# GpSimd's split of the projection's weights, and its bias sums, wait for the first norm's features

## The chip, the cores and the metric

The kernel runs on one core of a Trainium2 chip. The metric is the device time of one execution in microseconds, as the median of the runs shown; less is better.

## What is computed

A one-block vision tower on 1024 tokens (4 images of 256 patches, 64 pixels each): distances of each patch to 512 code blocks, then an attention with ReLU features, then a two-layer network with sign weights. Each of the last two reads a normalized input and is added to the stream. Cut to what matters:

```python
def reference(x, blocks, w_qkv, w_proj, b_proj, up_weight, down_weight, up_scale, down_scale, output_scale):
    h = mean_square_distance(blocks, x)                 # (4, 256, 512)
    # attention on layernorm(h)
    qkv = layernorm(h) @ w_qkv.T
    q, k, v = relu(q), relu(k), v                       # 16 heads of 32
    vk = einsum('bhen,bhdn->bhed', pad_one(v), k)
    out = einsum('bhed,bhdn->bhen', vk, q)
    out = out[:, :, :-1] / (out[:, :, -1:] + 1e-15)
    h = h + out @ w_proj.T + b_proj
    # network on layernorm(h)
    hidden = relu((layernorm(h) @ sign(up_weight).T) * up_scale)
    return h + (hidden @ sign(down_weight).T) * down_scale * output_scale
```

## The kernel before

The 1024 tokens are 8 tiles of 128 (`TT` = 8); the first four are one chunk (`TPC` = 4), and each image has two tiles (`TPB` = 2). All five engines run one program each, written out by hand, and meet by semaphores; an engine works its instructions strictly in order. Most products on TensorE are made from two halves of a number, a rounded one (`_hi`) and the rest (`_lo`), in three products. ScalarE writes the high halves, VectorE or GpSimd the low ones by a subtraction.

The work before and around the change, by engine:

- SyncE issues all loads at the start, among them `wp_raw` (the projection's weights, L257) and `bp_b` (its bias, L256). The weights of the network follow when their place in SBUF is free (L266 and L271; L271 waits for the fourth `VK` and for all `kq` splits of GpSimd).
- TensorE makes the distances tile by tile (L809, L810) and the centred weights `M` 0 to 2 (`centred`, L786 to L794), and then follows a list, `pe_order`: `kq` 0 to 3, `M` 1 and 2, `kq` 4 and 5, `G` 0, `kq` 6 and 7, `G` 1, `kq` 8 and 9, `VK` 0, `kq` 10 and 11, `VK` 1, `kq` 12, `out` 0, `kq` 13, `G` 2, `out` 1, `aT` 0, `kq` 14 and 15, `G` 3 and so on to `proj` and to the network. `kq` are the k and q tiles, `G` the sums of features over k, `VK` the products with v, `out` the attention's numerator and denominator, `aT` a transpose, `proj` the projection. `kq` 4 waits for copies that ScalarE makes (`m_dup`), `G` 0 for `xa_done`.
- VectorE takes the statistics of the first norm (L601 to L606) as the tiles come, then in `features()` (L608 to L620) the reciprocal root of the variance of all 8 tiles, as instructions on 128 x 8 values (L553 to L557, L613), and the features `xa` (L615 to L618). `m_low(1)` (L594) makes the low half that ScalarE's copies to `mb` and `ma` (L409, L410) wait for. Two low halves of k (L666) later, `feature_halves()` (L622 to L625) writes `xa_hi` and `xa_lo`, and the second of these increments `xa_done`.
- ScalarE copies tiles out of PSUM. For `kq` 8 to 15 it writes, after the high half (L454), the whole tile into `kq_full` (L460), which has two buffers, and for `i >= 10` it first waits until GpSimd has split the tile two before (`kq_plo`). TensorE's `kq` 12 and 13 wait for these copies (`kq_copy`, L850).
- GpSimd sets constants, splits the weights of the projection into `wp_hi` and `wp_lo` (L340 to L343), adds the bias to the first four tiles (`add_bias`, L346 to L351), and then splits `kq` 8 to 15 (L359), `vk` and the transposed tiles as they come. VectorE waits for `wp_lo` ahead of `out` 0 (L688), TensorE ahead of `proj` 0 (L942); the sum after `proj` waits for the bias (L711).

```python
            pool.wait_ge(ld_wp, 16)
            nc.gpsimd.tensor_scalar(wp_hi[:], wp_raw[:], 1.0, 0.0, ALU.mult, ALU.add).then_inc(wph_done, 1)
```

Of the kernel before, what the change touches and what calls it, by code (L numbers as in the profile page):

```python
# [29 lines left out]
def vit_tower(nc, uf_t, uf_tok, blocks, blocks_t, w_qkv, w_proj, b_proj, w_up, w_down, up_scale, down_scale,  # L30
# [12 lines left out]
    with ExitStack() as ctx:  # L43
# [8 lines left out]
        def sem(name):  # L52
            return ctx.enter_context(nc.semaphore(name))
# [7 lines left out]
            ("k_again", [P, 2, 4, C], f32), ("g_hi", [P, 2, C], f32r), ("g_lo", [P, 2, C], f32r),  # L61
            ("blk", [P, CT, PIX], f32), ("uft", [P, TT, PIX], f32), ("sq_junk", [P, TT, PIX], f32))
        _, _, kq_full = early(("k_too", [P, 2, 4, C], f32), ("g_too", [P, 4, C], f32), ("kq_full", [P, 2, C], f32))
        dn_raw = sb("dn_raw", [P, ST, C])
        q0_hi, q0_lo = early(("q0_hi", [P, CT, CH], f32r), ("q0_lo", [P, CT, CH], f32r))
# [62 lines left out]
        ve1_done, sd1_done, xa_done = sem("ve1_done"), sem("sd1_done"), sem("xa_done")  # L128
# [155 lines left out]
        def _(pool):  # L284
# [53 lines left out]
                pool.wait_ge(mask_set, 2 * h + 2)  # L338

            pool.wait_ge(ld_wp, 16)  # L340
            nc.gpsimd.tensor_scalar(wp_hi[:], wp_raw[:], 1.0, 0.0, ALU.mult, ALU.add).then_inc(wph_done, 1)
            pool.wait_ge(wph_done, 1)
            nc.gpsimd.tensor_tensor(wp_lo[:], wp_raw[:], wp_hi[:].bitcast(f32), ALU.subtract).then_inc(wpl_done, 1)  # L343
# [698 lines left out]
```

## Time and profile before

| | us |
|---|---|
| median of 3 runs | 222.17 |
| lowest and highest run | 221.9 and 224.56 |
| span of the profiled execution | 223.0 |
| TensorE busy in it | 202.3 |
| VectorE busy in it | 127.5 |
| ScalarE busy in it | 100.8 |
| GpSimd busy in it | 57.8 |

The profile is of one execution. Its span goes from the first to the last instruction; no other time of that execution is given. Times inside it are microseconds from the span's start. PE is TensorE (PEld its weight loads), DVE VectorE, ACT ScalarE, POOL GpSimd, SP SyncE; L341 is line 341 of the kernel. "PEclk" is TensorE's granted clock as a share of 2.4 GHz. A group with x4 has four instructions in a row. TensorE's instructions overlap, so their lengths add up to more than the time they take.

### The profile page before, as it was taken

How to read it: one execution, taken by the hardware profiler on the slowest of the kernel's cores; microseconds unless marked ns; L12 is line 12 of the kernel's file. 1: busy time of each engine (PE TensorE's matmuls, PEld its weight loads, DVE VectorE, ACT ScalarE, POOL GpSimd, SP SyncE). 2: the span in 40 equal slices, each digit the busy share in tenths (PEclk: the TensorE clock that was granted, in tenths of full speed). 3: DMA queues.
4: the chain of work that ended last, by engine and by line, in shares of the span. 5: the costliest groups of instructions: out<-in, count | busy, mean ns of one | idle time of the engine just before them, and what ended most of it. 6: DMA issues, size and time to landing. Idle time of an engine off the chain costs nothing.

```text
span 223.0 us, 2821 instructions
## 1 busy us (share of the span) xinstructions
PE 202.3 (91%) x954; PEld 163.4 (73%) x954; DVE 127.5 (57%) x240; ACT 100.8 (45%) x184; POOL 57.8 (26%) x67
## 2 busy tenths in 40 slices
PE   7789607999999859999999999999999999999991
PEld 7355205878988749887888878888888888888870
DVE  6588999576768886652645535332375242423265
ACT  5266404797128316262461626453636353544520
POOL 5274960286325392002020030000054000000022
PEclk9999965999999976999999999999999999999997
DMA  5995099000000199000000000000022000000005
GB/s 146 302 387 178 9 390 356 1 1 0 4 0 0 34 363 368 37 0 0 4 0 0 0 3 0 0 0 0 0 94 94 4 0 0 0 0 0 0 0 188
DMA packets 9115, 16.53 MB, mean 74 GB/s; under 512 B 1296, under 2 KB 1296, under 8 KB 9104
## 3 DMA queue, kind: packets, MB, share of 16 engines
q1 hardware_dynamic: 9104, 16.39, 21.1%
q8 instruction: 6, 0.10, 0.2%
q14 instruction: 5, 0.04, 0.1%
HBM read 14.30 MB, written 2.10 MB: 74 GB/s over the span
## 4 chain that ended last, share of the span: by engine, by line
PE 74%; DVE 14%; ACT 3%; DMA 3%; issue 2%; SPq 2%; POOL 0%; ACTq 0%; POOLq 0%
PE ps L818 27%; PE ps L833 24%; PE ps L952 6%; PE ps L917 4%; PE ps L937 3%; PE ps L878 3%; DMA uft<-uf_tok 3%; DVE t L554 2%; PE ps L894 2%; PE ps L865 1%; DVE t L725 1%; DVE st L601 1%; PE ps L866 1%; DVE x L732 1%; DVE h_sb L765 1%
## 5 line engine op out<-in xcount | busy, mean ns | idle before, releaser
L818 PE MATMUL ps<-x2t_hi,up_sgn 128*128 128x512 f32 (+1 forms) x136 | 53.2, 392 | 0.0
L818 PE MATMUL ps<-x2t_lo,up_sgn 128*128 128x512 f32 (+1 forms) x136 | 52.4, 387 | 0.0
L833 PE MATMUL ps<-dn_sgn,hid_hi 128*128 128x512 f32 x120 | 47.0, 392 | 0.0
L833 PE MATMUL ps<-dn_sgn,hid_lo 128*128 128x512 f32 x120 | 46.7, 389 | 0.0
L634 DVE CAST hid_hi<-hid 128x512 fp32r<-128x512 f32 x31 | 13.9, 448 | 56.8 <-ACT hid L433 56.7
L433 ACT ACTIVATE hid<-ps,us 128x512 f32<-128x512 f32 x32 | 22.0, 688 | 50.7 <-PE ps L818 50.6
L818 PEld LDWEIGHTS ps<-x2t_hi,up_sgn 128*128 128x128 f32 x136 | 27.1, 199 | 4.5
L818 PEld LDWEIGHTS ps<-x2t_lo,up_sgn 128*128 128x128 f32 x136 | 27.0, 199 | 4.6
L378 POOL TENSOR_TENSOR h_sb<-scaled,h_sb 128x512 f32<-128x512 f32 x6 | 7.8, 1329 | 79.6 <-DVE scaled L646 79.6
L833 PEld LDWEIGHTS ps<-dn_sgn,hid_lo 128*128 128x128 f32 x120 | 22.5, 188 | 4.6
L833 PEld LDWEIGHTS ps<-dn_sgn,hid_hi 128*128 128x128 f32 x120 | 22.5, 188 | 4.6
L636 DVE TENSOR_TENSOR hid_lo<-hid,hid_hi 128x512 fp32r<-128x512 f32 x31 | 22.4, 724 | 1.1
L426 ACT ACTIVATE up_sgn<-up_raw 128x512 fp32r<-128x512 f32 (+1 forms) x32 | 19.8, 623 | 0.0
L368 POOL TENSOR_TENSOR x2t_lo<-t_copy,x2t_hi 128x512 fp32r<-128x512 f32 x6 | 7.7, 1292 | 46.1 <-ACT t_copy L483 46.1
L429 ACT ACTIVATE dn_sgn<-dn_raw 128x512 fp32r<-128x512 f32 (+1 forms) x31 | 19.3, 623 | 0.0
L952 PE MATMUL ps<-wp_hi,at_hi 128*128 128x512 f32 x32 | 13.0, 406 | 0.0
L792 PE MATMUL ps<-w_sb,bc 128*128 128x512 f32 x24 | 11.2, 598 | 1.6 <-DMA w_sb<-w_qkv 1.6
L952 PE MATMUL ps<-wp_hi,at_lo 128*128 128x512 f32 x32 | 12.5, 391 | 0.0
L952 PE MATMUL ps<-wp_lo,at_hi 128*128 128x512 f32 x32 | 12.5, 390 | 0.0
L498 ACT ACTIVATE sd<-mv,eps 128x1 f32<-128x1 f32 x8 | 2.4, 295 | 22.3 <-DVE mv L716 22.3
L865 PE MATMUL ps<-u,ma 128*128 128x512 f32 x8 | 4.2, 530 | 8.6 <-ACT ma L410 8.6
L712 DVE TENSOR_TENSOR h_sb<-ps,h_sb 128x512 f32<-128x512 f32 x8 | 5.5, 688 | 10.3 <-PE ps L952 10.3
(158 smaller groups left out, 350.3 us busy)
## 6 DMA issues: line engine op xcount, KB each, us to landing
up_raw<-w_up SPq DMA_DIRECT2D x4, 1024.0 KB, 8.4
w_sb<-w_qkv SPq DMA_DIRECT2D x6, 512.0 KB, 7.6
dn_raw<-w_down SPq DMA_DIRECT2D x2, 1024.0 KB, 7.2
out<-h_sb SPq DMA_DIRECT2D x8, 256.0 KB, 2.0
dn_raw<-w_down SPq DMA_DIRECT2D x1, 1536.0 KB, 13.0
wp_raw<-w_proj SPq DMA_DIRECT2D x1, 1024.0 KB, 11.9
uf_raw<-uf_t SPq DMA_DIRECT2D x2, 256.0 KB, 5.3
dn_raw<-w_down SPq DMA_DIRECT2D x1, 512.0 KB, 3.1
```

The source lines that it names most:

```text
L368: nc.gpsimd.tensor_tensor(transposed(kind, i, 1), t_copy[:, n % 2, :].rearrange("p (g c) -> p g c", g=CT), transposed(kind, i, 0).bitcast( ...
L378: nc.gpsimd.tensor_tensor(h_sb[:, t, :], sums_of(t), h_sb[:, t, :], ALU.add).then_inc(fin_done, 1)
L426: nc.scalar.activation(up_sgn[:, step % 2], up_raw[:, :, bass.ds(c * P, P)], ACT.Sign).then_inc(upsgn_done, 1)
L429: nc.scalar.activation(dn_sgn[:, step % 2], dn_raw[:, c, :], ACT.Sign).then_inc(dnsgn_done, 1)
L433: nc.scalar.activation(hid[:, step % 2, :], ps[:, step % 2, :], ACT.Relu, scale=us[:, bass.ds(c, 1)]).then_inc(relu_done, 1)
L634: nc.vector.tensor_copy(hi, hid[:, slot, :]).then_inc(hidh_done, 1)
L636: nc.vector.tensor_tensor(lo, hid[:, slot, :], hi.bitcast(f32), ALU.subtract).then_inc(hidl_done, 1)
L792: last = mm(ps[:, 4 + i, :], bc[:, t, :], w_sb[:, t, col:col + C], start=(t == 0), stop=(t == CT - 1))
L818: last = mm(ps[:, step % 2, tokens], up_sgn[:, step % 2, t, :], x2t[chunk][part][:, t, tokens], start=(part == 0 and t == 0), stop=(part = ...
L833: last = mm(ps[:, acc_bank[chunk][i], :], half[:, step % 2, i * P:(i + 1) * P], dn_sgn[:, step % 2, :], start=(begin and part == 0), stop= ...
L917: last = mm(o[:, g // 2, g % 2, :], qs[i // TPC][a][:, g, (i % TPC) * P:(i % TPC + 1) * P], vks[b][:, b_i % 2, g, :], start=(j == 0), stop ...
L952: last = mm(ps[:, proj_bank(i), :], ats[a][:, i % 2, g, :], wps[b][:, g, :], start=(g == 0 and j == 0), stop=(g == CT - 1 and j == 2))
```

## The change

One wait more on GpSimd: ahead of the split of the projection's weights it also waits for `xa_done`, which VectorE's `feature_halves()` increments. Nothing else differs; the instructions behind the wait, and their order, are the same.

```diff
@@ -338,6 +338,7 @@
                 pool.wait_ge(mask_set, 2 * h + 2)
 
             pool.wait_ge(ld_wp, 16)
+            pool.wait_ge(xa_done, 1)
             nc.gpsimd.tensor_scalar(wp_hi[:], wp_raw[:], 1.0, 0.0, ALU.mult, ALU.add).then_inc(wph_done, 1)
             pool.wait_ge(wph_done, 1)
             nc.gpsimd.tensor_tensor(wp_lo[:], wp_raw[:], wp_hi[:].bitcast(f32), ALU.subtract).then_inc(wpl_done, 1)
```

## Rows read from the trace of the kernel before

**Rows 1.** Page: busy time and instructions of each engine; the last chain by engine.

```profile
PE 202.3 (91%) x954; PEld 163.4 (73%) x954; DVE 127.5 (57%) x240; ACT 100.8 (45%) x184; POOL 57.8 (26%) x67
...
PE 74%; DVE 14%; ACT 3%; DMA 3%; issue 2%; SPq 2%; POOL 0%; ACTq 0%; POOLq 0%
```

**Rows 2.** Chain that ended last, 20 to 47 us: start, length, engine, line.

```profile
33.88 0.60 ACT ma L410
...
45.88 0.49 ACT kq_full L460
```

**Rows 3.** Timeline of DVE, 19 to 36 us: start, length, line, out<-in, idle before.

```profile
20.63 1.44 DVE L606 TENSOR_SCALAR ve<-mv 128x8 f32<-128x8 f32 x1
22.35 0.20 DVE L553 RECIPROCAL y<-sd 128x8 f32<-128x8 f32 x1 [0.28 <-ACT sd L421]
22.59 4.09 DVE L554 TENSOR_TENSOR t<-y 128x8 f32<-128x8 f32 x1
...
30.36 1.18 DVE L613 TENSOR_TENSOR rr<-rs 128x8 f32<-128x8 f32 x1
31.58 0.69 DVE L615 TENSOR_TENSOR xa<-uft,rr 128x512 f32<-128x512 f32 x1
...
34.94 0.98 DVE L625 TENSOR_TENSOR xa_lo<-xa,xa_hi 128x784 fp32r<-128x784 f32 x1
```

**Rows 4.** Timeline of POOL, 20 to 57 us.

```profile
20.14 1.91 POOL L341 TENSOR_SCALAR wp_hi<-wp_raw 128x2048 fp32r<-128x2048 f32 x1 [3.13 <-DMA wp_raw<-w_proj]
22.13 4.52 POOL L343 TENSOR_TENSOR wp_lo<-wp_raw,wp_hi 128x2048 fp32r<-128x2048 f32 x1
26.61 4.91 POOL L349 TENSOR_TENSOR h_sb<-h_sb,bp_b 128x512 f32<-128x512 f32 x4
43.44 2.53 POOL L359 TENSOR_TENSOR k_lo<-kq_full,k_hi 128x512 fp32r<-128x512 f32 x2 [11.91 <-ACT kq_full L460]
...
49.07 2.85 POOL L359 TENSOR_TENSOR q_lo<-kq_full,q_hi 128x512 fp32r<-128x512 f32 x2
53.91 2.52 POOL L359 TENSOR_TENSOR q_lo<-kq_full,q_hi 128x512 fp32r<-128x512 f32 x2 [1.98 <-ACT kq_full L460]
```

**Rows 5.** Timeline of DVE, single instructions between 43 and 80 us.

```profile
44.01 0.71 DVE L678 TENSOR_TENSOR vk<-ps,mask 128x528 f32<-128x528 f32 x1 [0.90 <-PE ps L894]
...
48.06 1.48 DVE L683 TENSOR_TENSOR vk_lo<-vk,vk_hi 128x528 fp32r<-128x528 f32 x1 [0.71 <-ACT vk_hi L471]
...
64.62 0.33 DVE L724 SCALAR_TENSOR_TENSOR t<-mv,y 128x1 f32<-128x1 f32 x1
64.98 0.16 DVE L725 SCALAR_TENSOR_TENSOR t<-t,y 128x1 f32<-128x1 f32 x1
...
78.47 1.19 DVE L726 SCALAR_TENSOR_TENSOR rs<-t,y 128x1 f32<-128x1 f32 x1
```

**Rows 6.** Timeline of PE, single rows between 20 and 82 us.

```profile
22.46 3.60 PE L792 MATMUL ps<-w_sb,bc 128*128 128x512 f32 x8
34.62 0.76 PE L865 MATMUL ps<-u,ma 128*128 128x512 f32 x1 [8.56 <-ACT ma L410]
...
46.06 0.27 PE L894 MATMUL ps<-v_hi,g_lo 98*128 98x132 f32 x1
46.42 0.50 PE L865 MATMUL ps<-u,ma 128*128 128x512 f32 x1
...
81.29 1.09 PE L937 MATMUL ps<-ident,x 128*128 128x128 f32 x4 [2.69 <-DVE x L732]
```

**Rows 7.** Busy time by stretch: each engine's us (count), then PEclk, DMA, GB/s.

```profile
34.60:39.50 4.90, 4.88 (x12) 3.55 (x13) 4.27 (x7) 1.93 (x4) 0.00 (x0) 0.50 0.86 316
...
46.40:59.40 13.00, 12.98 (x93) 11.37 (x93) 9.37 (x21) 8.40 (x16) 7.99 (x7) 1.00 0.01 3
...
81.30:87.30 6.00, 6.00 (x29) 6.00 (x30) 3.55 (x9) 2.33 (x5) 3.47 (x3) 0.50 0.99 367
```

**Rows 8.** Timeline of ACT, the `kq_full` copy of tile 10.

```profile
45.78 0.59 ACT L460 ACTIVATE kq_full<-ps 128x512 f32<-128x512 f32 x1
```

## The prediction

> **What bounds the kernel now.** I read the page's busy shares and its chain first. TensorE (PE) is busy 91% of the span and holds 74% of the chain that ends last, VectorE (DVE) 14% [rows 1]. So nearly every stage is paid in PE time, and a change gains only where PE stands still. The chain between 20 and 47 us shows where that is: behind ScalarE's (ACT's) copy of `ma` at 33.88, which hangs on DVE's first norm, and behind ACT's `kq_full` copy at 45.88 [rows 2].
>
> The timeline of DVE shows what is odd. From L606 to L613 seven instructions handle 8 values per partition. The reciprocal takes 0.20 us; L606 takes 1.44, L554 4.09, L555 to L613 about 1.18 each [rows 3]. Beside them stands GpSimd (POOL): `wp_hi` from 20.14 to 22.05, `wp_lo` from 22.13 to 26.65, four bias sums to 31.52 [rows 4]. L606 ends at 22.07 and L554 at 26.68, as those two end, and the next four last one bias sum each (4.91 / 4 = 1.23). The same happens at 78.47, where a DVE instruction on one value takes 1.19 us; with POOL idle its neighbours take 0.16 [rows 5]. So a small DVE instruction waits for the POOL instruction beside it. An instruction that reads PSUM does not: L678 takes 0.71 us at 44.01, inside two POOL splits that run from 43.44 to 45.97 [rows 4, 5].
>
> PE has meanwhile finished its last weights product at 26.06 and stands for 8.56 us until 34.62 [rows 6]. After that stop its granted clock is 0.50 (1.2 GHz) from 34.60 to 39.50, 4.9 us long, and 1.00 (2.4 GHz) in the 13 us from 46.40 [rows 7].
>
> **The change: what it removes.** POOL's run of six instructions leaves the time of DVE's chain. L606 at 20.63 then costs 0.17 (between the 0.16 of L725 and the 0.20 of the reciprocal) and ends at 20.80. From there to the reciprocal's start is 22.35 - 22.07 = 0.28 us with ACT's square root in it, so 21.08; L554 follows 0.24 later at 21.32 [rows 3]. Five instructions from L554 to L613 at a pitch of 0.21 (L725 with its gap is 0.20 [rows 5]) bring L615 to 22.37 instead of 31.58: 9.21 us earlier. `xa_done`, at 34.94 + 0.98 = 35.92 before [rows 3], comes at 26.71. What ACT copies for DVE in between hangs on the same square root and moves up with it. If a small instruction costs as L724 did at 64.62, 0.36 to the next start [rows 5], the five take 0.75 more.
>
> PE cannot follow by 9.2 us: its weights product still ends at 26.06 [rows 6]. It goes on there without a stop, so the clock has no cause to fall. From 34.62 to the end of `VK` 1 at 46.33 it needed 11.71 us, 4.9 of them at half clock [rows 6, 7]; at full clock these 4.9 are 2.45, so 9.26 us, and `VK` 1 ends at 35.3.
>
> **What it adds.** Behind the new wait on POOL stand the two weight halves, four bias sums, and then the `kq` splits (L359) of tiles 8 to 15, which PE and ACT need. The six cost 31.52 - 20.14 = 11.38 us, the first split half of 2.53, 1.27 [rows 4]. From 26.71, with 0.05 for each handover, the first split ends at 39.46. `kq_full` has two buffers, so ACT's copy for tile 10 needs that split. It started at 45.78 [rows 8] and starts at 39.46 now: 6.32 us earlier, not 9.2. PE's `kq` 12 waits for this copy and moves from 46.42 [rows 6] to 40.1. PE therefore stands from 35.3 to 40.1: the stop of 8.56 us has become one of 4.8 us.
>
> The other waiters have room. DVE's `out` 0 and `proj` 0 need `wp_lo`, which comes at 33.3, and are due after 40; the bias sums end at 38.1, before any `proj`. The later splits follow at 1.27 us and are all back on time by `kq` 14, since POOL stood 1.98 us ahead of that tile's split [rows 4]. The wait moves no DMA, POOL issues none here, and SP's loads of `w_down` wait for `VK` 3, long after the last split.
>
> **The clock.** A stop of 8.56 us and one of 2.69 us, at 81.29, were both followed by half clock, for 4.9 us and 6.0 us after the restart [rows 6, 7]. A stop of 4.8 lies between the two, so I expect `kq` 12 and what follows at half clock for a while. From 46.40 to 59.40 PE was busy 12.98 of 13.00 us [rows 7], so what the clock takes there comes straight off the gain. I take 4.9 us at half, a loss of 2.45. Bounds: nothing if the clock stays, 3.0 by the longer row.
>
> **Sum.** 6.32 - 2.45 = 3.87 us. After `kq` 12 the order and all distances stay. The profiled span 223.0 would become 219.1; it lies 0.8 above the median of the runs, 222.17, and the page gives no other time of that execution. Against the median: 222.17 - 3.87 = **218.3 us**.
>
> One row speaks for a longer POOL queue. DVE's `vk_lo` at 48.06, with two SBUF inputs, ran into POOL's third pair of splits, which took 2.85 us against 2.53: 0.32 more [rows 4, 5]. The first `vk_lo` would now fall among the bias sums. I take nothing for it in the sum and 0.32 in the bound. The Trainium skill (page "SBUF — State Buffer", section "SBUF: two separate sides") says that VectorE and GpSimd share a port pair as an exclusive lock: whoever starts first has it for the whole instruction, and the other blocks. By that rule a `vk_lo` could hold POOL for its whole length, an estimated 0.71 us from L678's row, and the saving would be 3.2 us instead of 3.9; the pair's 0.32 is a part of one such hold.
>
> **The rivals.**
> - *The clock does not fall, or for much less.* The gain is up to 6.32 us: 215.8. For it: PE's stop shrinks from 8.56 to 4.8 us. Against it: the stop of 2.69 us was enough [rows 6, 7]. Chance 0.25, for 215.8 to 217.2.
> - *POOL's queue comes later still.* Slow small instructions (0.75), a held queue (0.32) and 3.0 for the clock leave 6.32 - 4.07 = 2.25 us: 219.9. For it: all three prices have a row. Against it: they would have to come together. By the lock of the page it is 0.4 more, 220.3, which I take as no end. Chance 0.15.
> - *DVE's small instructions are slow by themselves, so nothing is freed.* Then `xa_done` stays at 35.92, the tile 10 copy comes at 35.92 + 12.75 = 48.67 instead of 45.78, 2.9 us late, and PE gets a second stop of about 3 us, after which the 2.69 us row speaks for 3.0 more: 222.17 + 5.9 = 228.1. It decides if `xa_done` gains less than 2.9 us, that is, comes after 33.0. Against it: 0.16 us for such work beside an idle POOL, and ends that agree with POOL's to 0.03 us [rows 3 to 5]. Chance 0.05.
>
> **How the numbers follow.** The forecast, 217.2 to 219.4 around 218.3, has 0.55. The edge of 2%, about what a measurement of this kernel can tell from no change, lies at 217.7, only 0.6 us from it. So of faster by over 2% I give 0.40: the 0.25 of the first rival and 0.15 of the forecast's share, its part under that edge, where `xa_done` or the clock come out half a microsecond better. Within 2% has 0.40 of the forecast's share and the 0.15 of the late queue, 0.55; slower by over 2% has 0.05. The range reaches from 215.8, the full gain, to 219.9, the late queue; outside lie the slower rival and what no row prices.
>
> **What would show it.** Right: L554 to L613 about 0.2 us each; `xa_done` near 26.7; PE without a stop at 26.06; `wp_hi` starting at `xa_done`; ACT waiting about 4 us for POOL before `kq_full` of tile 10 near 39.5; PE's stop before `kq` 12, with half clock behind it; from there the old distances. Wrong: small DVE instructions still over 1 us; DVE's splits from PSUM stretched beside `wp_lo`; full clock after 40 us; or PE restarting elsewhere than at `kq` 12.

## The result, and the profile after

| | before | changed |
|---|---|---|
| median of 20 runs, us | 224.47 | 222.27 |
| lowest to highest, us | 221.9 to 226.03 | 220.96 to 223.1 |
| ratio of changed to before, 95% interval | | 0.9944, 0.9916 to 0.9972 |
| span of the profiled execution, us | 223.0 | 221.3 |
| own time of that execution, us | not given | 223.1 |

The change makes the kernel faster by 0.3 to 0.8% as the comparison goes. That ratio leaves out runs taken as disturbed, several of before among them, so it is nearer to 1 than the ratio of the medians, 0.990. The forecast was 218.3 us, 3.9 below a median of 222.17; the range ended at 219.9. Two things are visible at once. The direction and the place are as forecast, but the gain is smaller: 2.2 us by the medians, little more than half of the forecast, and less by the ratio. And the level that I subtracted from was low: over 20 runs the kernel before has a median of 224.47, not the 222.17 of the first three. The changed kernel's span and own time differ by 1.8 us, so the first profile of before, with its span of 223.0, stood for an estimated 224.8.

VectorE's timeline of the changed kernel (start, length, line, out<-in, idle before; lines from 341 on are one higher than in before):

```profile
21.82 0.17 DVE L607 TENSOR_SCALAR ve<-mv 128x8 f32<-128x8 f32 x1
22.27 0.20 DVE L554 RECIPROCAL y<-sd 128x8 f32<-128x8 f32 x1 [0.27 <-ACT sd L422]
22.51 0.17 DVE L555 TENSOR_TENSOR t<-y 128x8 f32<-128x8 f32 x1
...
23.32 0.17 DVE L614 TENSOR_TENSOR rr<-rs 128x8 f32<-128x8 f32 x1
23.52 0.69 DVE L616 TENSOR_TENSOR xa<-uft,rr 128x512 f32<-128x512 f32 x1
...
26.88 0.97 DVE L626 TENSOR_TENSOR xa_lo<-xa,xa_hi 128x784 fp32r<-128x784 f32 x1
...
31.36 1.28 DVE L667 SCALAR_TENSOR_TENSOR q_lo<-ps,q_hi 128x512 fp32r<-128x512 f32 x2
...
35.51 0.96 DVE L684 TENSOR_TENSOR vk_lo<-vk,vk_hi 128x528 fp32r<-128x528 f32 x1 [0.71 <-ACT vk_hi L472]
```

Against [rows 3]: what took 1.44, 4.09 and 1.18 us takes 0.17, with the same instructions on the same data. The splits that read PSUM (31.36, 0.64 each) take beside `wp_lo` what they took in before beside an idle GpSimd (33.15, two in 1.28 us).

GpSimd's timeline, and ScalarE's copy of tile 10, in the changed kernel:

```profile
28.04 1.92 POOL L342 TENSOR_SCALAR wp_hi<-wp_raw 128x2048 fp32r<-128x2048 f32 x1 [9.82 <-DVE xa_lo L626]
30.05 4.62 POOL L344 TENSOR_TENSOR wp_lo<-wp_raw,wp_hi 128x2048 fp32r<-128x2048 f32 x1
34.62 5.41 POOL L350 TENSOR_TENSOR h_sb<-h_sb,bp_b 128x512 f32<-128x512 f32 x4
39.99 4.96 POOL L360 TENSOR_TENSOR k_lo<-kq_full,k_hi 128x512 fp32r<-128x512 f32 x4
```

```profile
41.28 0.60 ACT L461 ACTIVATE kq_full<-ps 128x512 f32<-128x512 f32 x1 [5.32 <-POOL k_lo L360]
```

The run that ended at 31.52 [rows 4] now ends at 40.03, the first split at 41.25, and ScalarE's copy, which waited for nothing at 45.78 [rows 8], waits 5.32 us for it. TensorE (its timeline, then its waits, then the busy time by stretch, whose third number from the end is the granted clock):

```profile
26.68 0.79 PE L866 MATMUL ps<-u,ma 128*128 128x512 f32 x1
...
41.93 0.79 PE L866 MATMUL ps<-u,ma 128*128 128x512 f32 x1 [5.53 <-ACT kq_full L461]
...
51.41 0.48 PE L866 MATMUL ps<-u,ma 128*128 128x512 f32 x1
```

```profile
PE ps L866 <- ACT kq_full L461: 5.5, 1, 5.5
PE ps L938 <- DVE x L733: 3.6, 2, 2.7
```

```profile
36.30:40.40 4.10, 0.11 (x1) 0.00 (x0) 0.87 (x2) 0.00 (x0) 4.10 (x4) 1.00 0.90 330
40.40:41.90 1.50, 0.00 (x0) 0.00 (x0) 0.00 (x0) 0.62 (x2) 1.50 (x2) 0.50 0.04 16
41.90:50.60 8.70, 8.67 (x31) 7.42 (x31) 3.78 (x6) 4.26 (x8) 6.03 (x5) 0.50 0.00 1
50.60:60.00 9.40, 9.40 (x68) 8.40 (x68) 6.23 (x16) 4.17 (x8) 3.76 (x3) 1.00 0.01 3
...
81.40:84.70 3.30, 3.30 (x18) 3.30 (x17) 2.47 (x8) 1.45 (x3) 2.81 (x3) 0.50 1.03 378
```

The stop at 34.62 [rows 6] is gone: `kq` 4 starts at 26.68 right behind the weights product, and the granted clock is 1.00 from there to 36.4. A stop of 5.53 us stands ahead of `kq` 12, and behind it the clock is at half for 8.7 us, not 4.9 [rows 7]. From `kq` 12 to `kq` 14 TensorE needs 51.41 - 41.93 = 9.48 us; before it needed 51.97 - 46.42 = 5.55. The second wait in the list and the last stretch belong to the second stop [rows 6], which is as long as before (2.71 us); half clock behind it is 3.3 us here, not 6.0 [rows 7].

### The profile page after: what moved, and what is told of

The parts are those of the page before. It is cut to its first block, busy times and chain, and to the rows that moved or that the text cites. A ratio compares the mean times of both kernels' runs of the same rounds, so it can differ in the third digit from the quotient of the medians.

```text
span 221.3 us, 2821 instructions
## 1 busy us (share of the span) xinstructions
PE 202.8 (92%) x954; PEld 164.5 (74%) x954; DVE 118.2 (53%) x240; ACT 100.5 (45%) x184; POOL 58.6 (26%) x67
## 4 chain that ended last, share of the span: by engine, by line
PE 72%; DVE 11%; POOL 7%; DMA 3%; ACT 2%; SPq 2%; issue 2%; POOLq 0%; ACTq 0%
PE ps L819 26%; PE ps L834 25%; PE ps L953 6%; PE ps L918 5%; DMA uft<-uf_tok 3%; PE ps L938 3%; POOL h_sb L350 2%; POOL wp_lo L344 2%; PE ps L879 2%; PE ps L895 1%; DVE t L726 1%; DVE st L602 1%; DVE x L733 1%; DVE h_sb L766 1%; POOL wp_hi L342 1%
## 5 line engine op out<-in xcount | busy, mean ns | idle before, releaser
L819 PE MATMUL ps<-x2t_hi,up_sgn 128*128 128x512 f32 (+1 forms) x136 | 52.4, 388 | 0.0
L819 PE MATMUL ps<-x2t_lo,up_sgn 128*128 128x512 f32 (+1 forms) x136 | 51.7, 383 | 0.0
L819 PEld LDWEIGHTS ps<-x2t_lo,up_sgn 128*128 128x128 f32 x136 | 26.4, 194 | 4.6
L819 PEld LDWEIGHTS ps<-x2t_hi,up_sgn 128*128 128x128 f32 x136 | 26.4, 194 | 4.5
L350 POOL TENSOR_TENSOR h_sb<-h_sb,bp_b 128x512 f32<-128x512 f32 x8 | 10.5, 1349 | 0.0
```

What stands on the lines that cost most here:

```text
L350: nc.gpsimd.tensor_tensor(h_sb[:, t, :], h_sb[:, t, :], bp_b[:], ALU.add).then_inc(h_bias, 1)
L819: last = mm(ps[:, step % 2, tokens], up_sgn[:, step % 2, t, :], x2t[chunk][part][:, t, tokens], start=(part == 0 and t == 0), stop=(part = ...
```

## The experiments

**The theory** was that three things make up the result: the small instructions set free (9.2 us), most of that lost again as GpSimd's splits come late behind the weight halves and bias sums, and a further part lost to half clock after the new stop. The rivals were that the loss lies in only one of these, that the small instructions had other reasons, and that the front or the level of before explains the miss.

**The changed kernel again.** No edit.

> The changed kernel itself, beside the others on one chip. Both theories: ratio to before about 0.99, VectorE's small instructions at 0.17 us, a stop of TensorE of 5 to 5.5 us ahead of kq 12, and half clock for 5 to 9 us behind it. If the front (the loads) comes at the same time as in before, xa_done is 9.2 us earlier and the copy of tile 10 about 5.7 us earlier than in before.

Median 222.41 us, before on that chip 224.31; ratio 0.9976 (0.9936 to 1.0016). `xa_done` comes 6.71 us after the first aggregate of the norm (6.70 in the first profile), the tile 10 copy 20.15 after it (20.13). Half clock after the stop was shorter here:

```profile
41.40:48.50 7.10, 7.03 (x23) 5.78 (x24) 3.08 (x5) 3.69 (x8) 5.98 (x5) 0.50 0.00 1
```

So what GpSimd and VectorE set here repeats to 0.02 us, and the clock does not: 7.1 against 8.7 us. The interval of the ratio holds 1, so on this chip a gain of the change is not certain.

**The bias sums behind the splits.** Changed kernel, the first four bias sums moved:

```diff
-            add_bias(range(TPC))
             for kind, i in order:
@@ in the branch of the kq splits, behind the split
+                if (kind, i) == ("kq", 15):
+                    add_bias(range(TPC))
```

> The changed kernel with the first four bias sums moved behind the last kq split. Theory (GpSimd's queue takes the gain away through ACT's copy of tile 10, and the stop costs the clock on top): the first split starts some 5.4 us earlier than in the changed kernel, about when the copy of tile 10 wants it; TensorE's stop ahead of kq 12 falls from 5.5 us to under 1 us, the clock stays at 1.00 from 26 to 60 us, kq 12 starts near 36.5 instead of 46.4, and the time is some 9.5 us below before: ratio 0.957. Rival (the loss lies elsewhere, in the clock alone or later in the kernel): the stop goes but the end moves by 2 us or less, ratio 0.985 to 0.995. Second rival (bias sums at their new place hold VectorE's attention and norm instructions): 2 to 3 us of the gain come back later, ratio 0.97.

Median 214.14 us; ratio 0.9628 (0.9578 to 0.9678), a little short of the 0.957 expected. GpSimd, the copy of tile 10, `kq` 12, and the stretches 26 to 60 us and behind the second stop:

```profile
29.35 4.62 POOL L344 TENSOR_TENSOR wp_lo<-wp_raw,wp_hi 128x2048 fp32r<-128x2048 f32 x1
33.93 5.49 POOL L359 TENSOR_TENSOR k_lo<-kq_full,k_hi 128x512 fp32r<-128x512 f32 x4
...
46.35 5.00 POOL L350 TENSOR_TENSOR h_sb<-h_sb,bp_b 128x512 f32<-128x512 f32 x4
```

```profile
35.25 0.60 ACT L462 ACTIVATE kq_full<-ps 128x512 f32<-128x512 f32 x1
```

```profile
35.90 0.49 PE L867 MATMUL ps<-u,ma 128*128 128x512 f32 x1 [0.19 <-ACT kq_full L462]
```

```profile
26.00:60.00 34.00, 33.43 (x204) 28.04 (x203) 25.13 (x54) 19.55 (x39) 26.20 (x17) 1.00 0.35 125
...
71.90:75.20 3.30, 3.30 (x17) 3.30 (x17) 2.46 (x8) 1.40 (x3) 2.87 (x3) 0.50 1.02 385
```

Counted from the first aggregate of the norm, at 20.45 here and 21.15 in the changed kernel, the first split begins 5.4 us earlier. ScalarE's copy of tile 10 waits for nothing (the next one 0.62 us), and TensorE is busy 33.43 of 34 us at full clock. The four bias sums, 5.4 us of GpSimd's queue, were worth 8.3 us on this chip (222.41 to 214.14). At their new place they cost nothing that shows: `proj` 0 comes 28.89 us after the first aggregate, against 37.66 in the changed kernel and 39.42 before, and from there to the first product of the network's second half it takes 29.98 us, against 29.96, both with about 3.3 us at half clock behind the second stop.

**The same order without the new wait.** Kernel before, with the same diff.

> The kernel before (no new wait) with the first four bias sums moved behind the last kq split. Theory (each small VectorE instruction waits for the GpSimd instruction beside it): L554 is still held by wp_lo to its end, the five behind it fall from 1.18 to 0.17 us, xa_done comes 4.0 us earlier than in before, TensorE's stop falls from 8.6 to about 4.6 us, no split is late: 4 us below before, ratio 0.982. Rival (the small instructions are slow by themselves): nothing moves, ratio 1.00. The order of the queue alone gives less than the wait and the order together (ratio 0.957 expected there).

Median 220.13 us against 224.31; ratio 0.9894 (0.9831 to 0.9956). VectorE and the restart of TensorE:

```profile
22.50 4.09 DVE L555 TENSOR_TENSOR t<-y 128x8 f32<-128x8 f32 x1
26.63 0.17 DVE L556 TENSOR_TENSOR t<-t,ve 128x8 f32<-128x8 f32 x1
...
27.24 0.17 DVE L614 TENSOR_TENSOR rr<-rs 128x8 f32<-128x8 f32 x1
```

```profile
30.47 0.47 PE L866 MATMUL ps<-u,ma 128*128 128x512 f32 x1 [4.51 <-ACT ma L411]
```

Only the instructions beside a bias sum became short; the one beside `wp_lo` kept its 4.09 us. That settles what held them, instruction by instruction. The medians are 4.2 us apart, where 4 was expected; the ratio is nearer to 1 than the expected 0.982, as it is for the change itself. In the trace `proj` 0 comes 34.75 us after the first aggregate, 4.3 less than the mean of three profiles of before, 39.06. By the medians on this chip, order and wait together are worth 10.2 us, the order alone 4.2, the wait alone 1.9: the wait needs the order.

This run also has a stop of 4.51 us with the work of before behind it; half clock began 0.6 us behind the restart and lasted 3.3 us:

```profile
31.10:34.40 3.30, 3.30 (x9) 2.03 (x8) 3.30 (x6) 1.19 (x2) 0.00 (x0) 0.50 1.05 387
```

**TensorE kept at work in the stop.** Changed kernel, with products of a constant tile that feed nothing, first 9 and then 22:

```diff
+                    if i == 12:
+                        for _ in range(9):
+                            mm(ps[:, 4, 0:P], mean_w[:], mean_w[:], start=True, stop=True)
```

> The changed kernel with nine products of a constant tile on TensorE ahead of kq 12 (4.3 us at full clock), into a PSUM bank that is free there. They fill the stop and feed nothing. Theory (half clock after the stop cost 4.3 us on top of the queue): kq 12 starts when it did in the changed kernel, the granted clock stays 1.00 from 36 to 51 us, and kq 14 comes about 4 us earlier than in the changed kernel: ratio to before 0.972 against its 0.99. Rival (the queue of splits sets the pace there and the clock only fills waiting time): full clock, but new waits between kq 12 and kq 14 and the same end, ratio 0.99.

> The changed kernel with 22 products of a constant tile ahead of kq 12 instead of 9; nine took only 2.2 us and left a stop of 3.4 us, and half clock came as before. 22 take some 5.2 us at full clock and fill the stop of 5.5 us. Theory (half clock after the stop costs 3.4 to 4.2 us of the gain): kq 12 comes when it did in the changed kernel (13.6 us after xa_done), the clock stays at 1.00, from kq 12 to kq 14 it takes 5.6 us instead of 9 to 9.7, and the end is about 3.5 us below the changed kernel: 218.5 to 219.5, ratio about 0.975. Rival (the queue sets that stretch's pace): full clock, 9 us again, the same end, 222.3.

Nine products took 2.22 us and left a stop of 3.44; median 221.92 us, ratio 0.991 (0.9862 to 0.9958). The clock fell all the same, just behind the restart at 43.07:

```profile
37.40:43.00 5.60, 2.22 (x20) 2.03 (x19) 0.90 (x2) 0.58 (x2) 5.60 (x5) 1.00 0.66 240
...
43.60:50.30 6.70, 6.70 (x25) 5.54 (x23) 3.00 (x5) 3.58 (x7) 5.47 (x5) 0.50 0.00 1
```

The profile is of one of the two longest of ten runs (223.48 us; they go down to 220.0), so it does not show that the clock fell in all of them. I had sized the nine by a slower row, so this run did not test what it should, and is no verdict on the theory. With 22, on another chip (before 224.89 there), the median is 219.34 us, ratio 0.9778 (0.9703 to 0.9854). TensorE and the stretch from `kq` 12 to `kq` 14:

```profile
37.26 5.12 PE L848 MATMUL ps<-mean_w 128*128 128x128 f32 x44
43.00 0.50 PE L869 MATMUL ps<-u,ma 128*128 128x512 f32 x1 [0.62 <-ACT kq_full L461]
...
48.56 0.48 PE L869 MATMUL ps<-u,ma 128*128 128x512 f32 x1
```

```profile
43.00:48.56 5.56, 5.56 (x38) 4.76 (x39) 3.75 (x7) 4.13 (x8) 5.56 (x5) 1.00 0.01 1
```

`kq` 12 waits for the same copy at the same distance (20.18 us from the aggregate to the copy), the clock stays up, and the stretch takes 5.56 us as it did before the change. Nothing in GpSimd's queue changed, so the difference to the changed kernel was the clock: 2.9 us by the medians (222.27 - 219.34, on two chips), and 3.9 and 3.1 us by the traces, where `proj` 0 comes 33.79 us after the first aggregate instead of 37.66 and 36.89.

**The second place of the same kind.** [rows 5] show a held instruction at 78.47 too, and [rows 6] the stop of 2.69 us behind it. The run with the bias sums moved, and here the next four bias sums and the `vk` split wait until tile 3 is normalized:

```diff
                 if kind == "VK" and i >= 2:
                     ...
+                    if i == B - 1:
+                        pool.wait_ge(x2_done, TPC)
                     nc.gpsimd.tensor_tensor(vk_lo[:, i % 2], ...)
+                    if i == B - 1:
+                        add_bias(range(TPC, TT))
...
-                if (kind, i) == ("xT", 2):
-                    add_bias(range(TPC, TT))
```

> The bias sums moved as in the run before (behind the last kq split, with the new wait), and the same cure at the second place: the bias sums of tiles 4 to 7, and the vk split ahead of them, wait until VectorE has normalized tile 3. Theory: VectorE's L726, L727 and L733 there fall from 1.15, 1.20 and 1.46 us to 0.17, 0.17 and 0.55 but for the one that the transposed tile's split still holds; TensorE's stop ahead of xT 3 falls from 2.7 to about 0.8 us, and half clock after it, some 3.5 us long, goes: 2 to 4 us below the 214.1 of the run before, 210 to 212, ratio 0.945 to 0.955. Rival (that stop is set by something else, or the late bias holds proj 4 and the network's splits): 214, ratio 0.963.

On the chip of the 22 products, median 211.01 us; ratio 0.9418 (0.9349 to 0.9487), the fastest of all. VectorE there, and the stretch 66 to 90 us:

```profile
67.33 1.13 DVE L729 SCALAR_TENSOR_TENSOR t<-t,y 128x1 f32<-128x1 f32 x1
68.50 0.16 DVE L730 SCALAR_TENSOR_TENSOR rs<-t,y 128x1 f32<-128x1 f32 x1
68.69 0.55 DVE L736 TENSOR_SCALAR x<-h_sb,mv,rs 128x512 f32<-128x512 f32 x1
```

```profile
66.00:90.00 24.00, 22.93 (x129) 19.12 (x129) 16.08 (x34) 11.57 (x22) 9.09 (x7) 1.00 0.52 187
```

L730 and L736 are free; L729 is still held by the transposed tile's split. TensorE's stop there falls from 2.70 to 0.75 us, the clock stays up, and from `proj` 0 to the first product of the network's second half it takes 27.21 us instead of the 29.98 of the run with the first bias sums alone. The cause holds at a second place, and the version beats both kernels.

**The kernel before, two more profiles.** No edit.

> The kernel before once more, for one profile. In the two profiles of the changed kernel the first statistics began 1.2 and 0.7 us later than in before, behind loads that landed later (6.9 to 7.4 us against 6.3 for the tokens), though nothing of the change runs before 20 us. Theory (the landing of the first loads differs from run to run): here too the first aggregate of the norm begins between 19.8 and 22 us and not at 19.96 again. Rival (the front is later in the changed kernel only): 19.9 to 20.0.

> The same once more: a third profile of the kernel before, for the beginning of the norm's aggregates and for the length of half clock after its two stops. Theory: the beginning differs by some tenths of a microsecond to two from the other two profiles, and the stretches of half clock differ from 4.9 and 6.0 us by one or two. Rival: both as in the first profile.

224.74 and 222.2 us. The first aggregate of the norm, first in one and then in the other, the stretch of half clock behind the first stop in each, and the stretch behind the second stop in each:

```profile
20.54 0.64 DVE L604 BATCH_NORM_AGGREGATE mv<-st 128x2 f32<-128x6 f32 x8
```

```profile
20.51 0.64 DVE L604 BATCH_NORM_AGGREGATE mv<-st 128x2 f32<-128x6 f32 x8
```

```profile
35.10:39.30 4.20, 4.15 (x10) 3.02 (x11) 4.17 (x7) 1.72 (x3) 0.00 (x0) 0.50 1.04 379
```

```profile
35.20:38.70 3.50, 3.48 (x8) 2.59 (x9) 3.47 (x6) 1.69 (x3) 0.00 (x0) 0.50 1.05 387
```

```profile
81.50:87.00 5.50, 5.50 (x26) 5.50 (x27) 3.54 (x9) 1.85 (x4) 3.46 (x3) 0.50 0.96 359
```

```profile
81.10:87.00 5.90, 5.78 (x40) 5.30 (x41) 5.24 (x14) 4.03 (x7) 3.57 (x3) 1.00 0.97 363
```

The norm's aggregates began at 19.96 us in the profile that I predicted from, and at 20.5 in the two others: the front was early there, and the 21.15 in the changed kernel's profile need not be an effect of the change: nothing of the change runs before 20 us. Whether the front is later with the wait stays open, though. The four profiles without it begin at 19.84 to 20.54, the six with it at 20.45 to 22.26, and times are counted from the first aggregate here for that reason. Half clock behind the first stop lasted 4.2 and 3.5 us instead of 4.9, behind stops of 8.51 and 8.62 us. And the stretch around the second stop runs at half clock in some executions of before and at full clock in others (in the second profile the clock had fallen by 76.9 us already, ahead of a stop of only 1.18 us; in the third it stayed up through a stop of 2.70). From `proj` 0 to the first product of the network's second half it takes 31.2 and 31.0 us in the profiles with half clock, 28.7 in the one without. The runs on record bear this out: of 19 runs of before beside the first experiments, seven had a mean granted clock of 0.982 or 0.983 and a median of 222.27 us, and twelve had 0.948 to 0.968 and a median of 224.8. That is why before has runs near 222 and runs near 225, and why three of them could show 222.17.

## Why the prediction was wrong

**Right.** The held instructions: `xa_done` comes 6.70 us after the first aggregate instead of 15.96, a gain of 9.26 us where 9.21 was forecast. TensorE goes on at 26.68 without a stop, at full clock. Its new stop lies ahead of `kq` 12, behind the copy of tile 10, behind GpSimd's first split: the whole chain as forecast, 5.5 us long instead of 4.8. Splits from PSUM are not held, the small instructions are not slow by themselves.

**A term too small: GpSimd's queue.** From `xa_done` to the copy of tile 10 I had 12.75 us; it was 41.28 - 27.85 = 13.43. The bias sums took 5.41 us where they had taken 4.91, 0.14 more went at the handover and 0.10 in `wp_lo`, with 0.06 less in the rest. The 0.5 us lie where `vk_lo` of the first image stands (35.51, 0.96 us), inside the bias sums: the second of the four, from 35.85, took 1.73 us, the others 1.26 to 1.28. I had seen the row that prices this and put 0.32 into the bound and nothing into the sum. The Trainium skill (page "SBUF — State Buffer", section "SBUF: two separate sides") says that a VectorE instruction with two SBUF inputs and a GpSimd instruction that reads SBUF exclude each other for their whole lengths. The 0.5 us lie nearer to the hold of an estimated 0.71 us that I had worked out for that rule than to my nothing.

**The step that failed in the sum: the price of the clock.** I took 4.9 us at half clock behind the new stop, and 6.0 as the bound, from the two stretches in the trace. It was 8.7 and 7.1 us in the two profiles of the changed kernel. Measured as the way from `kq` 12 to `kq` 14 the loss is 9.48 - 5.55 = 3.93 and, in the second profile, 50.16 - 41.47 - 5.55 = 3.14 us, against 2.45 forecast. The run with 22 products shows it as a loss of its own. I had argued from the length of the new stop, which lies between the two old ones. The length does not decide: with the work of before behind the stop, half clock lasted 3.3 us after a stop of 4.51, and 4.9, 4.2 and 3.5 after stops of 8.56, 8.51 and 8.62. What follows the new stop is other work: two products of `kq` 12, twelve small ones of `out` 0, two of `kq` 13, six of `G` 2 and most of `out` 1 before the clock rose, where behind the stop of before it rose after four of `kq` and six of `G`. Why the clock stays down longer there is open; no run varies the work behind a stop and nothing else.

**The sum again,** from the first aggregate to `proj` 0 (the lines of before that I predicted from, then of the changed kernel):

```profile
19.96 0.64 DVE L604 BATCH_NORM_AGGREGATE mv<-st 128x2 f32<-128x6 f32 x8
...
59.38 0.47 PE L952 MATMUL ps<-wp_hi,at_hi 128*128 128x512 f32 x1
```

```profile
21.15 0.64 DVE L605 BATCH_NORM_AGGREGATE mv<-st 128x2 f32<-128x6 f32 x8
...
58.81 0.48 PE L953 MATMUL ps<-wp_hi,at_hi 128*128 128x512 f32 x1
```

Before: 39.42, 39.01 and 38.75 us in three profiles, mean 39.06. Changed: 37.66 and 36.89, mean 37.28. The gain is 1.8 us. By steps: the copy of tile 10 comes after 25.82, 25.42 and 25.16 us before (mean 25.47), 20.13 and 20.15 in the changed kernel, 5.3 us earlier instead of 6.32 (0.68 by the queue, 0.35 since the first profile had the longest way of the three). From this go 3.5 us for the clock (mean of 3.93 and 3.14) instead of 2.45. 5.3 - 3.5 = 1.8.

**Behind `proj` 0** the order is the same, but I had let all distances stay, and they did not. To the first product of the network's second half the changed kernel takes 29.96 and 29.88 us. That is about 1.1 us less than the two profiles of before with half clock there (31.17 and 30.96) and 1.2 more than the one without (28.71); against the mean of the three, 30.28, it is 0.4 less. With the 1.8 us this makes 2.2, which is what the medians show; from so few profiles, and with the front left out, it is an agreement and no proof. Why half clock behind the second stop is shorter in the changed kernel, about 3.3 us, is open.

**The larger part of the miss: the base.** I noted that the span, 223.0, lay above the median of three runs, and took the median all the same. With the 20 runs' 224.47 the same sum gives 220.6 and the range ends at 222.2. So more than half of the distance of 4.0 us between forecast and measurement, 2.3 us, is the level of before, and the rest is queue and clock, less the 0.4 us behind `proj` 0. A span that is longer than the median run was the sign that the profile and those runs were not of one kind. I worked out the gain in an execution with half clock behind the second stop and subtracted it from a time of the kind without, which is where the third profile puts 222.2 us. Against that kind the change saves next to nothing: the changed kernel has medians of 222.27 and 222.41.

**The chances.** The rival of the late queue came nearest, and had 0.15: it left 2.25 us of gain, and the medians show 2.2. That it is so near is in part luck. Its slow small instructions (0.75 us) did not come; the queue cost 0.68 us where it had 0.32, and the clock 3.5 where it had 3.0. The first rival, a clock that stays up, is refuted by both profiles of the changed kernel, the third by the small instructions at 0.17 us.

## What to carry to other kernels

A wait in an engine's queue holds up everything behind it, so give every instruction behind it the date at which it is needed and let the early ones pass: here four bias sums, needed 20 us later, stood ahead of splits that were needed at once, and moving them turned 2 us of gain into 10. A stop that moves on TensorE is paid twice, once as the stop and once as half clock behind it, and the second price is not to be read off the stop's length: here even the longest row of before, 6.0 us, was too short for the 7.1 and 8.7 us that came. Small instructions in a chain on VectorE that last over a microsecond beside a busy GpSimd are worth looking for in every stage; this kernel had two. And before a saving is subtracted from a measured time, the profile and that time have to be of one kind of execution.

## What was not expected of the hardware

Half clock lasted 7.1 and 8.7 us after a stop of 5.5 us, but 3.5 to 4.9 us after stops of 8.5 to 8.6, and 3.3 us after one of 4.51: the length of the stop does not set it. Products that fill 2.22 of 5.60 us did not keep the clock in the one execution profiled (it fell behind the restart), those that fill 5.12 us did, also in one execution. After a second stop of 2.69 and of 2.70 us, in the first and the third profile of before, one execution was at half clock and the other was not; after 2.71 us, in both profiles of the changed kernel, half clock lasted about 3.3 us. And in the second profile of before the clock fell at 76.9 us without a stop right ahead of it: behind a stop of 0.91 us TensorE had worked without a gap since 74.52, on a transpose and the small products of a `VK` and an `out`. Such products stand behind the new stop too; whether that is why the clock stayed down there is not shown.
